# Message-passing kernel: gathered rows added tile by tile instead of in pairs of tiles

### Which function is being tuned?

```python
h = jnp.maximum(_layernorm(x, axis=-1), 0.0)
nodes_i = node_states[vertices[:, 0]]      # node_states = h
nodes_j = node_states[vertices[:, 1]]
messages = _mlp3(jnp.concatenate([nodes_i, nodes_j, edges], axis=1), mW1, mb1, mW2, mb2, mW3, mb3)
summed = segment_sum(messages, vertices[:, 0], N) + segment_sum(messages, vertices[:, 1], N)
...
# second layer: out = gelu(D^-1/2 (A + I) D^-1/2 (h W) + b), with A counted from the same edges
```

### Which lines change?

The two additions of 128x512 in a group become four of 128x256, one for each tile. Each waits for the two gathers of its own tile and raises `pair_added` by one, so that the semaphore rises by four in a group instead of two. TensorE waits before the transpose of each tile of the first bank instead of before every second one.

```diff
                 for t in range(GT):
-                    if k == 0 and t % 2 == 0:
-
-                        pe.wait_ge(pair_added, 2 * g + (t // 2 + 1))
+                    if k == 0:
+                        pe.wait_ge(pair_added, GT * g + (t + 1))
                     mm = nc.tensor.matmul(z1t_bank[k][:, t * P:(t + 1) * P], got[:, b, t, 0, part], ident[:, :],
                                           start=False, stop=True, is_transpose=True, skip_group_check=True)
...
             def add_pairs(g, b, n):
 
-                for half in range(2):
-                    tiles = slice(2 * half, 2 * half + 2)
-                    for t in (2 * half, 2 * half + 1):
-                        dve.wait_ge(ga_done[b][t], 16 * (n + 1))
-                        dve.wait_ge(gb_done[b][t], 16 * (n + 1))
-                    nc.vector.tensor_tensor(got[:, b, tiles, 0, :], got[:, b, tiles, 0, :], got[:, b, tiles, 1, :],
+                for t in range(GT):
+                    dve.wait_ge(ga_done[b][t], 16 * (n + 1))
+                    dve.wait_ge(gb_done[b][t], 16 * (n + 1))
+                    nc.vector.tensor_tensor(got[:, b, t, 0, :], got[:, b, t, 0, :], got[:, b, t, 1, :],
                                             ALU.add).then_inc(pair_added, 1)
```

### What did one profiled run look like?

How to read it: one execution, slowest core, us unless ns; L and a number is a source line. 1 busy time by engine, 2 the same in 40 slices (tenths; PEclk the granted TensorE clock), 3 DMA queues, 4 the chain that set the end, 5 groups by cost and what they waited for, 6 DMA issues and landing times.

```text
span 764.8 us, 13342 instructions
## 1 busy us (share of the span) xinstructions
PE 736.9 (96%) x4171; PEld 620.5 (81%) x4171; DVE 729.3 (95%) x1506; ACT 524.4 (69%) x711; POOL 538.5 (70%) x533
## 2 busy tenths in 40 slices
PE   7579999999999999999999999999999999999896
PEld 6468888888888888888888888888888888888755
DVE  7879999999999999999999999999999999999775
ACT  3257777777777777777877777777777777776633
POOL 3677777777777777777777777777777777777100
PEclk9899999999999999999999999999999999999999
DMA  7534443444434443344433444434443444432000
GB/s 228 161 115 131 126 129 113 127 128 125 125 116 125 132 125 124 117 125 125 127 122 118 130 125 126 125 117 124 128 127 113 124 130 128 128 112 83 0 1 28
DMA packets 42567, 90.15 MB, mean 118 GB/s; under 512 B 11137, under 2 KB 17921, under 8 KB 42497
## 3 DMA queue, kind: packets, MB, share of 16 engines
q0 software_dynamic: 24576, 67.14, 28.5%
q1 hardware_dynamic: 17920, 22.16, 9.8%
HBM read 86.64 MB, written 2.62 MB: 117 GB/s over the span
## 4 chain that ended last, share of the span: by engine, by line
PE 89%; POOL 3%; DVE 3%; issue 2%; DMA 1%; ACT 1%; DVEq 0%; SPq 0%; POOLq 0%
PE bank L623 31%; PE bank L602 22%; PE bank L612 15%; PE bank L582 7%; PE bank L588 7%; PE bank L641 4%; POOL tab_sb L443 2%; POOL tab_sb L451 1%; PE bank L715 1%; PE bank L760 1%; DMA table_a<-tab_sb 1%; PE bank L723 1%; PE bank L709 0%; DVE ring L1000 0%; DVE h_sb L921 0%
## 5 line engine op out<-in xcount | busy, mean ns | idle before, releaser
L443 POOL DMA_INDIRECT tab_sb<-table_a,ends_i x256 | 263.7, 1030 | 83.8 <-issue 77.7
L451 POOL DMA_INDIRECT tab_sb<-table_b,ends_i x256 | 262.0, 1023 | 78.0 <-issue 78.0
L807 ACT ACTIVATE dist<-iota_h,neg_mid 128x1026 f16<-128x1026 f16 (+1 forms) x256 | 292.3, 1143 | 0.0
L1000 DVE TENSOR_SCALAR ring<-dist,half_gap,times 128x1026 fp32r<-128x1026 f16 (+1 forms) x256 | 276.4, 1081 | 1.7 <-ACT dist L807 0.6
L623 PE MATMUL bank<-ring,m_hi 128*128 128x512 f32 x512 | 172.2, 418 | 0.1
L797 ACT ACTIVATE h_sb<-bank,b_sb 128x512 f32<-128x512 f32 x128 | 87.6, 684 | 122.5 <-PE bank L602 122.5
L623 PE MATMUL bank<-ring,m_lo 128*128 128x512 f32 x512 | 161.0, 395 | 0.0
L602 PE MATMUL bank<-ring,w_hi 128*128 128x512 f32 x512 | 150.0, 394 | 1.4 <-DVE ring L980 1.4
L1051 DVE TENSOR_SCALAR oh_key<-iota_h,key_f,minus_base 128x258 bf16<-128x258 f16 x321 | 128.5, 400 | 0.0
L612 PE MATMUL bank<-w_sb,h_sb 128*128 128x128 f32 x1024 | 126.3, 277 | 0.0
L588 PE MATMUL bank<-ident,tab_sb 128*128 128x128 f32 x512 | 113.7, 276 | 9.2 <-DVE tab_sb L1042 9.2
(11 more groups left out here) (182 smaller groups left out, 627.3 us busy)
## 6 DMA issues: line engine op xcount, KB each, us to landing
e_raw<-edge_attr_t SPq DMA_DIRECT2D x128, 128.0 KB, 3.1
tab_sb<-table_a,ends_i POOLq DMA_INDIRECT x256, 2.8
tab_sb<-table_b,ends_i POOLq DMA_INDIRECT x256, 2.9
table_a<-tab_sb SPq DMA_DIRECT2D x4, 256.0 KB, 3.3
table_b<-tab_sb SPq DMA_DIRECT2D x4, 256.0 KB, 3.0
x_sb<-x SPq DMA_DIRECT2D x2, 256.0 KB, 3.2
w_sb<-mW SPq DMA_DIRECT2D x2, 256.0 KB, 5.3
out<-oh_key SPq DMA_DIRECT2D x4, 128.0 KB, 1.8
```

The lines of the kernel that those rows point to most:

```text
L443: nc.gpsimd.indirect_dma_start(got[:, b, t, 0, :], None, table_a, bass.IndirectOffsetOnAxis(ap=ends_i[:, 0, tile:tile + 1], axis=0),).then ...
L451: nc.gpsimd.indirect_dma_start(got[:, b, t, 1, :], None, table_b, bass.IndirectOffsetOnAxis(ap=ends_i[:, 1, tile:tile + 1], axis=0),).then ...
L807: nc.scalar.activation(to, of, ACT.Abs, bias=neg_mid[:, bass.ds(g * GT + t, 1)]).then_inc(dist_ready, 1)
L1000: nc.vector.tensor_scalar(to, of, half_gap[:, tile], times[:, tile], ALU.is_equal, ALU.mult).then_inc(inc_ready, 1)
```

### How fast was the old version?

| | |
|---|---|
| time, median of 3 runs | 766.78 us (765.67 to 767.01) |
| the profiled execution | 766.8 us, span 764.8 us |
| TensorE (PE) matmuls busy | 736.9 us, 96% of the span |
| VectorE (DVE) busy | 729.3 us, 95% |
| ScalarE (ACT) busy | 524.4 us, 69% |
| GpSimd (POOL) busy | 538.5 us, 70% |
| chain of waits that ended last | PE 89%, POOL 3%, DVE 3%, issue 2%, DMA 1%, ACT 1% |
| mean granted TensorE clock | 0.993 |

### Did it help?

The kernel now needs 0.61% more time.

With four additions of one tile each the kernel takes 771.49 us (median of 10 runs), before it 766.74 us: a ratio of 1.0061, 95% interval 1.0048 to 1.0074. It is slower by 4.75 us, 0.6%. Two of the ten, 787.62 and 790.42 us, are much slower executions, for which no cause is known, and the ratio leaves them out; the other eight have a median of 770.92 us, 4.18 us above the kernel before. The profiled execution took 772.04 us, its span is 770.3 us, and the granted clock 0.994.

The account below looks back on a forecast made before the run. TensorE sets the pace, VectorE just behind. Four additions cost VectorE 0.12 to 0.13 us more a group; minus 0.06 us slack, it becomes the pace by 0.07 us, 4.5 us in 64 groups: 771.0 us, range 766.0 to 776.0.

Parts of the forecast that it names:

- TensorE's waits: Before the transposes of the first bank's tiles: two more waits a group on TensorE, put at nothing.
- slack: VectorE's hold between low part and distance comparison: about 0.12 us free in two groups, 0.06 us in one.
- The price of the split: VectorE's additions: four at 0.33 us take an estimated 1.32 us, 0.12 to 0.13 us more a group.
- The sum: Repeating groups: added cost minus 0.06 us slack makes VectorE the pace by 0.07 us a group, 4.5 us in 64.
- the gain at the start: First tile released earlier to TensorE: can gain some tenths of a us, once, at the kernel's start.
- The earlier release: First tile of a group, added sooner for TensorE's transpose: gains little, some tenths of a us once at the start.
- The way to the other side: VectorE's unoverlapped places around the low edges absorb 0.13 us; time stays 767 us; chance of within 0.2%: 0.30.

### Why was the prediction right?

**The cause.** In the repeating groups two engines run at almost the same pace, TensorE with 10.67 us a group and VectorE with 10.60 us. Four additions of 128x256 instead of two of 128x512 cost VectorE 0.14 us more a group; it becomes the slower one with 10.74 us, and TensorE waits for the last addition of every second group. 60 groups went from 641.20 to 645.42 us, 4.22 us of the 4.75 us between the medians, 766.74 and 771.49 us. With the four additions kept and TensorE's waits left as they were, the kernel took 772.57 us and the group 10.737 us, as with the whole change. With the additions left at two and 0.17 us of other work a group given to VectorE, it took 773.41 us and the group 10.765 us, which is the 0.17 us less the gap of 0.07. With the four additions kept and one small one-hot instruction a group taken away from VectorE, it took 767.81 us, 0.1% above the kernel before; only about 0.06 us of that instruction's 0.16 us arrived, so this run alone would be weak support.

**Who sets the pace, and how far the other is behind.** The prediction read TensorE as the pace and gave VectorE 0.06 us a group of slack, from a single hold of 0.12 us in two groups, of VectorE's comparison before it starts. Right. The hold ends when ScalarE has made the distances (410.27 us, the comparison starts at 410.30), and ScalarE had waited for TensorE's transposes before it made them; so TensorE does set the pace there. VectorE's own period shows in the first groups of the kernel before, which it runs ahead of TensorE: 21.21 us for two groups against 21.35 us, so 0.07 us a group. The shares of busy time, 96% and 95%, would not have given it; they barely moved.

**The price of the split.** The prediction put two more instructions a group at 0.12 to 0.13 us, from the interval of a reduction over 128x256, 0.33 us. That is another kind of instruction; that it hands over after nearly the same time as an addition of this size, 0.335 us, was partly luck. Measured from the start of the additions to the next instruction, one addition of 128x1024 takes 1.13 us, two of 128x512 take 1.20 us, four of 128x256 take 1.34 us: 0.07 us for each instruction at equal data, so 0.14 us. The Trainium skill, VectorE: DVE Perf Modes, section The TRN2 errata, says that the latency of SBUF is exposed between instructions, so that a large tile pays it once and many small tiles pay it each. The trace agrees, with 0.07 us a time.

**The sum.** 0.13 less 0.06 us, 0.07 us a group, in 64 groups 4.5 us. Measured: 10.737 less 10.668, 0.069 us a group. Both terms were a little small, the slack by up to 0.01 us and the price by 0.01 to 0.02 us, and their difference was right. From 766.78 us the sum leads to 771.3 us. The prediction says 771.0 us and does not say where the rest went; if it is the gain at the start, no such gain was seen. It also counts 64 groups; in the 60 that were compared the loss is 4.22 us, and the other 0.5 us between the medians lies outside these groups or in the scatter of single executions, which the prediction did not count. The mechanism and its size a group were right; that the total came within 0.5 us was in part luck.

**TensorE's waits.** The prediction put them at nothing, since a transpose behind a satisfied wait followed no later than another. Right: with two additions and all four waits the kernel took 767.43 us, a ratio of 1.0006 (0.9996 to 1.0016), and the group stayed at 10.668 us.

**The earlier release.** The prediction let it gain some tenths of a microsecond at the start and nothing later. In the loop it gains nothing: with four additions but TensorE waiting for the tiles in pairs, as before, the group was 10.737 us just the same. TensorE is busy with the attribute matmuls for most of the additions, and what it waits for is the last one. At the start no gain was seen: the fourth group began at 64.96 us after and 64.36 us before, which is within what single executions show there (64.09 to 66.20 us in the kernels of the experiments).

**The way to the other side.** The prediction feared that the unoverlapped places around the low edges were hidden slack. They are not: from the start of the instruction ahead of it to its own it is still 1.36 us, and from there to the next 0.72 us, though VectorE is now the pace. The instruction works on the upper 64 partitions, its neighbours on all 128. The Trainium skill, VectorE: DVE Perf Modes, section Two Vector instructions with no wait between them, has an instruction that starts in another quadrant of partitions than the one before wait until every earlier one has finished, and the trace agrees: the low edges start at 412.54 us, 0.03 us after the comparison ahead of them ended (411.18 + 1.33), where other neighbours start about 0.09 us before that end.

**What it did not look at.** GpSimd was no part of the prediction. The chain that ended last names it after the change, with 69% of the span, and a gather beside the additions grew from 1.59 to 1.74 us. In the kernel before it follows VectorE: its long gather begins 0.51 us after the additions while VectorE runs at 10.60 us a group and 0.50 us after them once TensorE holds VectorE at 10.67 us, and the 0.12 us of that hold reappear in one gather (1.05 us early, 1.17 us later). The growth of the one long gather does not set the pace either: with VectorE given other work the time rose to 773.41 us while that gather stayed at 1.59 to 1.60 us, and with VectorE relieved the time fell to 767.81 us while it stayed at 1.73 us. In both runs other gathers changed with VectorE's work, so these two runs by themselves do not rule out GpSimd as a whole. What speaks against it is that in the changed kernel VectorE's instructions take what they took before, the comparisons 0.81 and 1.33 us, while it is the gathers that are longer than their 0.95 us.

**What stays open.** One addition for all four tiles gained nothing, as two engines at nearly one pace would have it, but its median was 769.82 us, 0.4% above the kernel before, with times from 765.75 to 772.68 us. The two executions with a profile, 765.75 and 766.84 us, show the groups of before, so the cause of the longer ones is not known.

### What carries over to other kernels?

Where two engines both look full, find each one's own period: in the groups before they lock, or from the one place where an engine is held. A cost on the engine behind is paid only beyond the gap (here 0.07 us a group): 0.14 us more cost 0.07 us, and 0.17 us more cost 0.10 us. A cost smaller than the gap was not tried. Splitting an instruction for an earlier release pays only where somebody waits for the first part; here TensorE had other work in that time, so only the fixed 0.07 us of each added VectorE instruction was left. When the chain that ended last jumps to another engine, test it before believing it: load and relieve the engine you had in mind, and look whether the other keeps its place against it when the pace changes.

### What did the runs show that was not expected?

- Taking a 128x128 one-hot instruction of 0.16 us from VectorE gave back only about 0.06 us a group, because the 128x1024 comparison behind the low part then took 0.91 instead of 0.81 us in each group. It now starts 0.55 us after a gather began on GpSimd instead of 0.72 us; that the gather is the reason was not tested. A change on one engine can lose most of its worth again a few instructions later.
- A gather of GpSimd takes 0.95 us mostly, but 1.59 us when it begins 0.5 us into the two additions of every second group, 1.74 us with four additions, and 1.53 us with one addition of 128x1024 in their place. Which of the VectorE instructions there holds it was not separated.
- GpSimd shows no wait in the loop and still keeps a fixed place against VectorE, because its gathers grow with what VectorE does beside them. An engine without waits need not be the one that sets the pace.
